# A different slot order for the small steps of a selective-scan stage

## Chip, cores and metric

One core of one Trainium2 chip runs the whole kernel. The metric is device time in microseconds (us). A profile taken by the hardware shows one execution. Its engines are PE (TensorE, matmul), PEld (its weight loads), DVE (VectorE), ACT (ScalarE), POOL (GpSimd) and SP (SyncE, which issues the DMAs).

## The reference

32 rows of 512 tokens pass through a tower with a width of 64: a token embedding with layer norm, a state-space mixer ("mamba") of two layers, a mixture of experts, an attention block and a second mixture of experts. The change touches the two mamba layers alone. Cut to what matters, a layer computes:

```python
h = h + mamba_mixer(rms_norm(h, norm_w[i]), ...)   # 2 layers, H = 64, D = 256, N = 16 states

u, gate = split(h @ inproj_w.T)
u = silu(causal_conv4(u) + conv_b)
dt_r, Bm, Cm = split(u @ xproj_w.T)
dt = softplus(dt_r @ dtproj_w + dtproj_b)
h_t = exp(dt_t * A) * h_(t-1) + (dt_t * u_t) * B_t  # for each of 256 channels and 16 states
y = sum_n(h * C) + u * D_param
return (y * silu(gate)) @ outproj_w.T
```

## The kernel before

The stages run one after another. `mamba_stage` is called once for each layer and takes the 32 rows in order. Channels lie on the partitions, in two halves of 128 (NC = 2), and the 512 tokens lie along the free dimension. Each row is a loop over the 16 states, n = 0 to 15. A written-out program for each engine says in what order it works, and semaphores tie the programs together.

- **DVE**, for state n: two scans of 128x512 (line 872), then the product with C of state n-1 over 128x1024 (`times_c`, line 881). States 0, 4, 8 and 12 have their product made by POOL instead (line 622). For state 15 it comes in state 0 of the next row.
- **POOL**, for state n: `state_input`, the product dt·u·B for the scan (line 612, `m_dBu`). It may be up to 8 states ahead (RING = 8). At the end of a row it makes the step sizes of the next row in a chain: `exact_part` (line 589), `step_sizes` (598), `weighted_u` (604). Only then comes `state_input` of the next row, with the product of state 12 between its states 1 and 2.
- **ACT** makes the decay exp(dt·A) for each scan (line 754). There are 32 of these in a row, i = 0 to 31, two for each state, into three slots in PSUM, so that decay i waits for scan i-3.
- **PE** spreads C of a state over the partitions (`c_row`, line 994, `m_Cb`) and sums the products into `m_Y` (lines 1008 and 1015).

Between these stand the small steps that finish the row before or prepare the next rows. Three tables say in which slot each one goes: `MAMBA_VECTOR` and `MAMBA_TENSOR` by state n, `MAMBA_SCALAR` by decay i. In a slot the step stands behind the scans and `times_c` (DVE), behind the decay (ACT), and behind `c_row` and `sum_state` (PE). The body of the row reads them as follows.

```python
for n in range(NS):                      # DVE
    scan(r, n)
    if n and n - 1 not in ON_POOL:
        times_c(r, n - 1)
    ...
    if back and n == MAMBA_VECTOR["residual"]:
        residual(r - 1)
```

The steps that matter here, each with its lines:

- DVE `gated` (889) multiplies `m_Y` of the row before with its gate. PE's first `sum_state` of the row (state 1) waits for it, and so does `output` (1030), which stands behind that and projects the result into `m_W`. DVE `residual` (893) waits for `output` and adds to the row of `H`.
- ACT `stage_gate` (694) and `activate` (701, Silu) prepare the next row. PE `project_ssm` (962) waits for them. Then come ACT `high_part`, `middle_part`, `low_part` (711 to 722) and PE `take_high`, `take_middle` (967 to 973) and `project_dt0/1` (985), then ACT `softplus0/1` (730, 731), `softplus_exp` (735), `softplus_one` (739) and `softplus_log` (745).
- DVE `rounding_loss` (853 to 856) waits for `softplus_log`. POOL's `exact_part` waits for it, for its second instruction (854).
- ACT `squares` (663), DVE `sum_squares` (848), ACT `inverse_rms` (670, 672) and `normalise` (678) normalise a row that comes two or three rows later. PE `transpose` (937) and ACT `copy_xT` (686) turn it, then PE `project_u0/1` (946) and `project_gate` (954) project it.

Of the kernel before, what the change touches and what calls it, by code (L numbers as in the profile page):

```python
# [86 lines left out]
def token_stage(net, X):  # L87
# [11 lines left out]
    with ExitStack() as ctx:  # L99
# [280 lines left out]
        def _(pe):  # L380
# [9 lines left out]
            for p in range(PAIRS):  # L390
# [10 lines left out]
                last.then_inc(z_ready, 1)  # L401


MAMBA_VECTOR = {"gate_output": 2, "residual": 4, "sum_squares": 10, "rounding_loss": 12}
MAMBA_SCALAR = {"stage_gate": 7, "activate": 9, "high_part": 13, "normalise": 19, "middle_part": 15, "squares": 10,
                "softplus0": 22, "low_part": 17, "softplus1": 23, "softplus_exp": 23, "softplus_one": 25,
                "softplus_log": 25, "copy_xT": 29, "stage_u0": 31, "stage_u1": 31}
MAMBA_TENSOR = {"output": 1, "project_ssm": 2, "take_high": 3, "project_dt0": 3, "take_middle": 3, "project_dt1": 6,
                "skip": 6, "transpose": 11, "project_u0": 11, "project_u1": 11, "project_gate": 15}
RING = 8  # L410
POOL_LAG = 5
LOADED = 4
# [9 lines left out]
def mamba_stage(net, X, layer):  # L422
# [11 lines left out]
    with ExitStack() as ctx:  # L434
# [213 lines left out]
        def _(act):  # L648
# [11 lines left out]
            def squares(r):  # L660

                wait_all(act, act_passed, (ssq_ready, r))
                nc.scalar.activation(sq[:], row(r), ACT.Square).then_inc(sq_ready, 1)
# [25 lines left out]
            def stage(r, pieces):  # L689
                act.wait_ge(silu_done, r)  # L690
                for j in pieces:
                    act.wait_ge(proj_ready, r * 4 + (j + 1))
                    bias = conv_b[:, j:j + 1] if j < NC else 0.0
                    nc.scalar.activation(raw[:, j, :], (W0, W1)[j % 2], ACT.Identity, bias=bias).then_inc(staged, 1)

            def activate(r, k):
                act.wait_ge(staged, r * 4 + 4)
                if not (isinstance(r, int) and r == 0):

                    act.wait_ge(yg_ready, r - 1)  # L700
                nc.scalar.activation(ug[k][:], raw[:], ACT.Silu).then_inc(silu_done, 1)

            def high_part(r, k):
                act.wait_ge(ssm_ready, r + 1)

                act.wait_ge(dt_ps_ready, r * 2)
                if not (isinstance(r, int) and r == 0):

                    act.wait_ge(cb_ready, r * NV - NV)
                act.wait_ge(b_stored, r * 32)  # L710
                nc.scalar.copy(ssm[:], W1)
                nc.scalar.copy(parts[k][:], W1[0:DT0, :]).then_inc(hi_ready, 1)

            def middle_part(r, k):
                m = slice(PART, 2 * PART)
                act.wait_ge(high_taken, r + 1)
                nc.scalar.copy(parts[k][m, :], W1[m, :]).then_inc(mid_ready, 1)

            def low_part(r, k):
                lo = slice(2 * PART, 3 * PART)  # L720
                act.wait_ge(middle_taken, r + 1)
                nc.scalar.copy(parts[k][lo, :], W1[lo, :]).then_inc(lo_ready, 1)
# [24 lines left out]
            def decays(r, k, i):  # L747
                n, c = divmod(i, NC)
                if i == 0:
                    act.wait_ge(dt_ready, r + 1)  # L750

                before = i - SLOTS if i >= SLOTS else max(range(i, NS * NC, SLOTS)) - NS * NC
                act.wait_ge(scan_done, r * (NS * NC) + (SCANS + before + 1))
                nc.scalar.activation(dA[:, i % SLOTS, :], dt[k][:, c, :], ACT.Exp, scale=decay[:, c, n:n + 1]).then_inc(da_ready, 1)  # L754
# [22 lines left out]
            def body(r, k, back, more, norm, far):  # L777
                for i in range(NS * NC):
                    decays(r, k, i)
                    if more and i == MAMBA_SCALAR["stage_gate"]:  # L780
                        stage(r + 1, range(NC, 2 * NC))
                    if more and i == MAMBA_SCALAR["activate"]:
                        activate(r + 1, 1 - k)
                    if far and i == MAMBA_SCALAR["squares"]:
                        squares(r + 3)
                    if more and i == MAMBA_SCALAR["high_part"]:
                        high_part(r + 1, 1 - k)
                    if more and i == MAMBA_SCALAR["middle_part"]:
                        middle_part(r + 1, 1 - k)
                    if more and i == MAMBA_SCALAR["low_part"]:  # L790
                        low_part(r + 1, 1 - k)
# [25 lines left out]
        def _(dve):  # L817
# [25 lines left out]
            def sum_squares(r):  # L843
                dve.wait_ge(sq_ready, r + 1)
                if not (isinstance(r, int) and r == 0):

                    dve.wait_ge(log_var_ready, r)
                nc.vector.reduce_sum(ssq[:], sq[:], axis=AX).then_inc(ssq_ready, 1)

            def rounding_loss(r):  # L850

                dve.wait_ge(log_ready, r + 1)
                nc.vector.scalar_tensor_tensor(W0, W0, -1.0, ex[:, 0], ALU.add, ALU.subtract).then_inc(lost_ready, 1)
                nc.vector.scalar_tensor_tensor(ex[:, 1], W1, -1.0, ex[:, 1], ALU.add, ALU.subtract).then_inc(lost_ready, 1)  # L854
                dve.wait_ge(lost_ready, r * NC + 1)
                nc.vector.tensor_tensor(pos[:, 0], pos[:, 0], W0, ALU.subtract).then_inc(exact0_ready, 1)
# [18 lines left out]
            def times_c(r, n):  # L875
                q, j = r * NS + n, r * NV + place[n]
                dve.wait_ge(scan_done, q * NC + (SCANS + NC))
                dve.wait_ge(cb_ready, j + 1)

                dve.wait_ge(summed, j + 1)  # L880
                nc.vector.tensor_tensor(hC[place[n] % 2][:], hs[n % RING][:], Cb[:].unsqueeze(1).to_broadcast([P, NC, S]),  # L881
                                        ALU.mult).then_inc(hc_ready, 1)

            def gated(r, k):
                dve.wait_ge(summed, r * NV + (CREDIT + NV))
                dve.wait_ge(pool_summed, r * NP + NP)

                dve.wait_ge(out_ready, r)
                nc.vector.tensor_tensor(yg[:], Y[:], gate[k], ALU.mult).then_inc(yg_ready, 1)  # L889

            def residual(r):
                dve.wait_ge(out_ready, r + 1)
                nc.vector.tensor_tensor(row(r), row(r), W0[:, 0:T * D].rearrange("p (t d) -> p t d", d=D),
                                        ALU.add).then_inc(x_done, 1)
# [6 lines left out]
            def body(r, k, back, more, norm, far):  # L901
                for n in range(NS):
# [3 lines left out]
                    if back and n == 0:  # L906
                        times_c(r - 1, NS - 1)
                    if back and n == MAMBA_VECTOR["gate_output"]:
                        gated(r - 1, 1 - k)
                    if back and n == MAMBA_VECTOR["residual"]:  # L910
                        residual(r - 1)
                    if far and n == MAMBA_VECTOR["sum_squares"]:
                        sum_squares(r + 3)
                    if more and n == MAMBA_VECTOR["rounding_loss"]:
                        rounding_loss(r + 1)
# [9 lines left out]
        def _(pe):  # L925
# [70 lines left out]
            def skip_path(r, k):  # L996

                pe.wait_ge(silu_done, r + 1)
                for c in range(NC):
                    nc.tensor.matmul(Y[:, c, :], w_skip[:, c, :], u[k][:, c, :], start=False, stop=False)  # L1000
# [11 lines left out]
            def sum_pool_state(r, n, c):  # L1012
                j = ON_POOL.index(n)
                pe.wait_ge(pool_hc_ready, r * NP + (j + 1))
                last = nc.tensor.matmul(Y[:, c, :], net.ident[:], hC_pool[j % 2][:, c, :], start=False, stop=(n == ON_POOL[-1]))  # L1015
                if c == NC - 1:
                    last.then_inc(pool_summed, 1)
# [33 lines left out]
            def body(r, k, back, more, norm, far):  # L1051
                for n in BY_VECTOR:
# [9 lines left out]
                    if n == NS - 1:  # L1062
                        for c in range(NC):
                            sum_pool_state(r, ON_POOL[-1], c)
                    if n == MAMBA_TENSOR["skip"]:
                        skip_path(r, k)
                    if back and n == MAMBA_TENSOR["output"]:
                        output(r - 1, more)
                    if more and n == MAMBA_TENSOR["project_ssm"]:
                        project_ssm(r + 1, 1 - k)  # L1070
                    if more and n == MAMBA_TENSOR["take_high"]:
                        take_high(r + 1, 1 - k)
                    if more and n == MAMBA_TENSOR["project_dt0"]:
                        project_dt(r + 1, 0)
                    if more and n == MAMBA_TENSOR["take_middle"]:
                        take_middle(r + 1, 1 - k)
# [1215 lines left out]
```

## Time and profile before

| | us |
|---|---|
| median of 3 runs | 5821.57 (5817.5 to 5829.03) |
| profiled execution | 5816.18 |
| span in its trace, first to last instruction | 5814.4 |
| PE busy | 4936.8 (85%) |
| DVE busy | 4616.2 (79%) |
| POOL busy | 3875.5 (67%) |
| ACT busy | 3645.8 (63%) |
| `gated` of the first and the last row (both layers, 64 rows) start at | 319.6 and 3818.9 |

The busy shares are means over stages with different limits. The two mamba layers fill the span from about 262 to 3822 us, and only there do the moved steps run. A row of them takes about 54.4 us. The profiled execution took 5.4 us less than the median of the runs.

### The profile page before, as it was taken

Reading aid. Unit: us, or ns where it says so; the run is one execution under the profiler, and the core shown is the slowest. Engines: PE = TensorE matmul, PEld = TensorE weight load, DVE = VectorE, ACT = ScalarE, POOL = GpSimd, SP = SyncE. Lnnn points to the kernel's source line nnn. Section 1 sums busy time; section 2 is a strip of 40 time slices with the busy share of each in tenths; the row PEclk is TensorE's granted clock in tenths of the full one; section 3 lists DMA queues with packets and bytes.
Section 4 is the critical chain, followed back from the end, with each engine's and each line's share of the span. In section 5 each row is a group of like instructions: output and inputs, shape, how many; then the busy total and the mean of one; then the engine's idle time right before and its main releaser. Section 6 shows DMA issues by size and latency. Waiting matters only on the chain. (4 is left out here: it accounts for less than half of the span.)

```text
span 5814.4 us, 79081 instructions
## 1 busy us (share of the span) xinstructions
PE 4936.8 (85%) x18188; PEld 2225.6 (38%) x18188; DVE 4616.2 (79%) x6613; ACT 3645.8 (63%) x5802; POOL 3875.5 (67%) x2223
## 2 busy tenths in 40 slices
PE   4488888888988678888888888869999777699999
PEld 4233333333333223333333333324444344344443
DVE  7499999999999779999999999965555355555654
ACT  3577777777777477777777777635545466444443
POOL 5599999999999679999999999932222011022222
PEclk7699999999999889999999999989999899899999
DMA  8133323322333223233233223300000000000000
GB/s 227 51 97 95 103 93 96 103 94 96 100 95 98 65 87 102 91 94 102 94 95 103 93 95 100 98 30 5 6 5 5 1 0 0 12 6 5 6 5 7
DMA packets 226191, 386.80 MB, mean 67 GB/s; under 512 B 45592, under 2 KB 50521, under 8 KB 226102
## 3 DMA queue, kind: packets, MB, share of 16 engines
q1 hardware_dynamic: 226102, 385.76, 21.4%
q8 instruction: 38, 0.62, 0.0%
q14 instruction: 51, 0.42, 0.0%
HBM read 374.64 MB, written 11.01 MB: 66 GB/s over the span
## 5 line engine op out<-in xcount | busy, mean ns | idle before, releaser
L872 DVE TENSOR_TENSOR_SCAN m_hs<-m_dA,m_dBu 128x512 f32<-128x512 f32 x2048 | 2367.3, 1206 | 85.3 <-POOL m_dBu L612 54.6
L612 POOL TENSOR_TENSOR m_dBu<-m_dtu,m_Bs 128x1024 f32<-128x1024 f32 x1024 | 2382.3, 2358 | 24.7 <-POOL m_dtu L604 24.2
L754 ACT ACTIVATE m_dA<-m_dt,m_decay 128x512 f32<-128x512 f32 x2048 | 1366.9, 686 | 724.4 <-DVE m_hs L872 723.3
L1008 PE MATMUL m_Y<-m_hC,ident 128*128 128x512 f32 x3072 | 1522.9, 619 | 46.1 <-DVE m_yg L889 46.1
L881 DVE TENSOR_TENSOR m_hC<-m_hs,m_Cb 128x1024 f32<-128x1024 f32 x768 | 920.0, 1198 | 18.3 <-PE m_Cb L994 15.1
L1397 ACT ACTIVATE f_hid<-f_h_ps 128x1024 f32<-128x1024 f32 x512 | 525.1, 1026 | 647.3 <-PE f_h_ps L1726 638.7
L1008 PEld LDWEIGHTS m_Y<-m_hC,ident 128*128 128x128 f32 x3072 | 601.3, 198 | 539.3 <-issue 448.6
L1726 PE MATMUL f_h_ps<-f_xc,f_w1s 64*128 64x512 f32 x2048 | 668.0, 687 | 0.1
L622 POOL TENSOR_TENSOR m_hC_pool<-m_hs,m_Cs 128x1024 f32<-128x1024 f32 x256 | 604.5, 2361 | 30.2 <-PE m_Y L1015 30.2
L1589 DVE TENSOR_TENSOR f_xc<-f_xT,f_c_ps 128x512 f32<-128x512 f32 x384 | 263.6, 686 | 405.3 <-PE f_c_ps L1717 377.2
L994 PE MATMUL m_Cb<-m_parts,m_pick 96*128 96x512 bf16 x768 | 305.2, 397 | 287.5 <-DVE m_hC L881 286.9
L1737 PE MATMUL f_y_ps<-f_hid,f_w2s 128*64 128x512 f32 x2048 | 499.3, 608 | 35.8 <-ACT f_yT L1424 35.8
L1015 PE MATMUL m_Y<-m_hC_pool,ident 128*128 128x512 f32 x1024 | 502.0, 592 | 0.0
L994 PEld LDWEIGHTS m_Cb<-m_parts,m_pick 96*128 96x128 bf16 x768 | 79.1, 103 | 745.8 <-DVE m_hC L881 640.0
L1329 POOL TENSOR_SCALAR f_rstd<-f_total 128x4 f32<-128x4 f32 x32 | 6.2, 193 | 506.1 <-DVE f_total L1612 506.1
L946 PE MATMUL m_W<-m_xT,m_w_u 128*128 128x512 f32 x512 | 243.2, 618 | 95.0 <-ACT m_xT L687 95.0
L1015 PEld LDWEIGHTS m_Y<-m_hC_pool,ident 128*128 128x128 f32 x1024 | 194.3, 190 | 245.3 <-issue 245.3
L1737 PEld LDWEIGHTS f_y_ps<-f_hid,f_w2s 128*64 128x64 f32 x2048 | 131.0, 138 | 404.5 <-issue 225.8
L1726 PEld LDWEIGHTS f_h_ps<-f_xc,f_w1s 64*128 64x128 f32 x2048 | 259.1, 201 | 64.7 <-issue 40.1
L1897 POOL TENSOR_SCALAR a_rstd<-a_total 128x4 f32<-128x4 f32 x32 | 6.2, 193 | 341.1 <-DVE a_total L2004 341.1
L589 POOL TENSOR_TENSOR m_pos<-m_pos,m_ex 128x512 f32<-128x512 f32 x64 | 81.3, 1270 | 183.8 <-DVE m_ex L854 183.8
L1030 PEld LDWEIGHTS m_W<-m_w_out,m_yg 128*128 128x128 f32 x1024 | 153.2, 228 | 52.8 <-issue 48.4
(258 smaller groups left out, 6849.8 us busy)
## 6 DMA issues: line engine op xcount, KB each, us to landing
m_Bs<-m_b_rows SPq DMA_DIRECT2D x1024, 256.0 KB, 3.2
m_Cs<-m_c_rows SPq DMA_DIRECT2D x256, 256.0 KB, 3.4
ids<-in_id_syscall SPq DMA_DIRECT2D x16, 512.0 KB
ids<-in_id_opcode SPq DMA_DIRECT2D x16, 512.0 KB
ids<-in_id_event SPq DMA_DIRECT2D x16, 256.0 KB
ids<-in_id_fault SPq DMA_DIRECT2D x16, 256.0 KB
ids<-in_id_transition SPq DMA_DIRECT2D x16, 256.0 KB
kept_h<-h SPq DMA_DIRECT2D x16, 256.0 KB, 6.9
```

The costliest lines, as they stand in the source:

```text
L612: nc.gpsimd.tensor_tensor(dBu[n % RING][:], dtu[:], Bs[n % LOADED][:].unsqueeze(1).to_broadcast([P, NC, S]), ALU.mult).then_inc(dbu_ready, 1)
L622: nc.gpsimd.tensor_tensor(hC_pool[j % 2][:], hs[n % RING][:], Cs[:, j, :].unsqueeze(1).to_broadcast([P, NC, S]), ALU.mult).then_inc(pool_h ...
L754: nc.scalar.activation(dA[:, i % SLOTS, :], dt[k][:, c, :], ACT.Exp, scale=decay[:, c, n:n + 1]).then_inc(da_ready, 1)
L872: nc.vector.tensor_tensor_scan(hs[n % RING][:, c, :], dA[:, i % SLOTS, :], dBu[n % RING][:, c, :], 0.0, ALU.mult, ALU.add).then_inc(scan_d ...
L881: nc.vector.tensor_tensor(hC[place[n] % 2][:], hs[n % RING][:], Cb[:].unsqueeze(1).to_broadcast([P, NC, S]), ALU.mult).then_inc(hc_ready, 1)
L994: nc.tensor.matmul(Cb[:], pick[:, place[n], :], parts[k][:], start=True, stop=True).then_inc(cb_ready, 1)
L1008: last = nc.tensor.matmul(Y[:, c, :], net.ident[:], hC[place[n] % 2][:, c, :], start=(n == BY_VECTOR[0]), stop=False)
L1015: last = nc.tensor.matmul(Y[:, c, :], net.ident[:], hC_pool[j % 2][:, c, :], start=False, stop=(n == ON_POOL[-1]))
L1397: nc.scalar.activation(hid[i % RING][:], h_ps[i % 2][:], ACT.Relu).then_inc(hid_ready, 1)
L1589: nc.vector.tensor_tensor(xc[p % XC][:], xT[k][:], c_ps[:], ALU.mult).then_inc(xc_ready, 1)
L1726: last = nc.tensor.matmul(h_ps[i % 2][:, h, :], w1[h * D:(h + 1) * D, i, :], xc[p % XC][h * D:(h + 1) * D, :], start=True, stop=True)
L1737: last = nc.tensor.matmul(y_ps[h * D:(h + 1) * D, :], w2[:, i, h, :], hid[i % RING][:, h, :], start=(i == 0), stop=(i == Q - 1))
```

## The change

Only numbers in the three tables change. Every instruction, its shape and its operands stay as they are, and only the place in its engine's order moves. On SP and POOL nothing moves. ACT's `inverse_rms` goes where `softplus_log` goes.

```diff
-MAMBA_VECTOR = {"gate_output": 2, "residual": 4, "sum_squares": 10, "rounding_loss": 12}
-MAMBA_SCALAR = {"stage_gate": 7, "activate": 9, "high_part": 13, "normalise": 19, "middle_part": 15, "squares": 10,
-                "softplus0": 22, "low_part": 17, "softplus1": 23, "softplus_exp": 23, "softplus_one": 25,
-                "softplus_log": 25, "copy_xT": 29, "stage_u0": 31, "stage_u1": 31}
-MAMBA_TENSOR = {"output": 1, "project_ssm": 2, "take_high": 3, "project_dt0": 3, "take_middle": 3, "project_dt1": 6,
-                "skip": 6, "transpose": 11, "project_u0": 11, "project_u1": 11, "project_gate": 15}
+MAMBA_VECTOR = {"gate_output": 2, "residual": 3, "sum_squares": 2, "rounding_loss": 11}
+MAMBA_SCALAR = {"stage_gate": 8, "activate": 8, "high_part": 12, "normalise": 4, "middle_part": 13, "squares": 1,
+                "softplus0": 17, "low_part": 17, "softplus1": 18, "softplus_exp": 20, "softplus_one": 24,
+                "softplus_log": 24, "copy_xT": 27, "stage_u0": 31, "stage_u1": 31}
+MAMBA_TENSOR = {"output": 1, "project_ssm": 1, "take_high": 2, "project_dt0": 3, "take_middle": 3, "project_dt1": 5,
+                "skip": 7, "transpose": 10, "project_u0": 11, "project_u1": 11, "project_gate": 15}
```

## Rows read from the trace of the kernel before

**Rows 1.** Busy time in most of the first mamba layer (windows; PE, PEld, DVE, ACT, POOL).
```profile
320.00:1998.00 1678.00, 1470.18 (x3859) 623.29 (x3858) 1634.20 (x1537) 1221.76 (x1838) 1604.62 (x706) 0.97 0.31 96
```
**Rows 2.** Waits of DVE, first layer (320 to 1998): total us, times, longest.
```profile
DVE m_hs L872 <- POOL m_dBu L612: 21.0, 20, 1.2
DVE m_hs L872 <- ACT m_dA L754: 9.8, 12, 1.0
DVE m_hC L881 <- PE m_Cb L994: 5.3, 11, 1.0
```
**Rows 3.** Waits of DVE, second layer (2133 to 3819).
```profile
DVE m_hs L872 <- POOL m_dBu L612: 32.6, 30, 1.3
DVE m_hC L881 <- PE m_Cb L994: 9.8, 18, 0.9
```
**Rows 4.** DVE's timeline at two rows' starts: start, length, engine, line, operation, count, wait.
```profile
3061.71 1.22 DVE L889 TENSOR_TENSOR m_yg<-m_Y,m_ug 128x1024 f32<-128x1024 f32 x1
...
3112.71 2.34 DVE L872 TENSOR_TENSOR_SCAN m_hs<-m_dA,m_dBu 128x512 f32<-128x512 f32 x2 [1.25 <-POOL m_dBu L612]
...
3116.07 1.22 DVE L889 TENSOR_TENSOR m_yg<-m_Y,m_ug 128x1024 f32<-128x1024 f32 x1
...
3120.57 2.33 DVE L872 TENSOR_TENSOR_SCAN m_hs<-m_dA,m_dBu 128x512 f32<-128x512 f32 x2
```
**Rows 5.** Timeline of POOL at the end of the row that starts at 3116.07.
```profile
3150.72 1.27 POOL L589 TENSOR_TENSOR m_pos<-m_pos,m_ex 128x512 f32<-128x512 f32 x1 [1.22 <-DVE m_ex L854]
3152.16 2.36 POOL L598 TENSOR_TENSOR m_dt<-m_pos,m_log_ex 128x1024 f32<-128x1024 f32 x1 [0.17 <-POOL m_pos L589]
3154.60 2.37 POOL L604 TENSOR_TENSOR m_dtu<-m_dt,m_ug 128x1024 f32<-128x1024 f32 x1
...
3164.26 6.97 POOL L612 TENSOR_TENSOR m_dBu<-m_dtu,m_Bs 128x1024 f32<-128x1024 f32 x3
```
**Rows 6.** Timeline of DVE in states 10 to 12 of the same row.
```profile
3142.31 0.41 DVE L848 TENSOR_REDUCE m_ssq<-m_sq 128x4 f32<-128x256 f32 x1
3142.64 2.33 DVE L872 TENSOR_TENSOR_SCAN m_hs<-m_dA,m_dBu 128x512 f32<-128x512 f32 x2
3144.89 1.20 DVE L881 TENSOR_TENSOR m_hC<-m_hs,m_Cb 128x1024 f32<-128x1024 f32 x1
...
3149.36 0.69 DVE L853 SCALAR_TENSOR_TENSOR m_W<-m_W,m_ex 128x512 f32<-128x512 f32 x1
```
**Rows 7.** Timeline of ACT there: `softplus_one` and `softplus_log`.
```profile
3144.88 1.04 ACT L739 ACTIVATE m_W<-m_ex 128x1024 f32<-128x1024 f32 x1
3145.94 1.28 ACT L745 ACT_TABLE_LOAD   x1
3147.23 1.02 ACT L745 ACTIVATE m_log_ex<-m_W 128x1024 f32<-128x1024 f32 x1
```
**Rows 8.** Timeline of PE around `gated` of the same row.
```profile
3116.21 0.39 PE L994 MATMUL m_Cb<-m_parts,m_pick 96*128 96x512 bf16 x1 [1.20 <-DVE m_hC L881]
3117.35 1.98 PE L1008 MATMUL m_Y<-m_hC,ident 128*128 128x512 f32 x4 [0.74 <-DVE m_yg L889]
3119.17 1.89 PE L1030 MATMUL m_W<-m_w_out,m_yg 128*128 128x64 f32 x16
```
**Rows 9.** Timeline of DVE and PE in another row.
```profile
3007.55 1.22 DVE L889 TENSOR_TENSOR m_yg<-m_Y,m_ug 128x1024 f32<-128x1024 f32 x1
...
3011.39 2.82 PE L1030 MATMUL m_W<-m_w_out,m_yg 128*128 128x64 f32 x16
```
**Rows 10.** Line 1030 in two of 62 windows behind `gated` (PE, PEld, clock, DMA).
```profile
431.01:433.21 2.20, 0.46 (x5) 0.79 (x5) 0.59 0.69 218
...
3119.07:3121.27 2.20, 1.89 (x16) 1.75 (x15) 1.00 0.66 229
```
**Rows 11.** Timeline of ACT in states 2 to 5: `stage_gate` and `activate`.
```profile
3115.04 1.08 ACT L694 ACTIVATE m_raw<-m_W 128x512 f32<-128x512 f32 x2 [0.39 <-PE m_W L954]
...
3120.46 1.91 ACT L701 ACTIVATE m_ug<-m_raw 128x2048 f32<-128x2048 f32 x1
```

## The prediction

> **What bounds the kernel now.** I read the page first (its busy shares hide the stages), then the busy times of a mamba layer alone, then who waits for whom there, then one row on each engine's timeline. In the layer DVE is busy for 1634.2 of 1678 us and POOL for 1604.6 [rows 1]. Both are nearly full, and a gain can only come from DVE's waits. The scans wait for 21.0 + 9.8 us in one layer and 32.6 us in the other, 63.4 us in all, or 1.02 us in each of the 62 rows that follow a layer's first one [rows 2, 3]. On the timeline it is one event a row: the scan of state 2 waits for POOL's input, 1.25 us in the row shown [rows 4]. `times_c` waits for C another 5.3 + 9.8 = 15.1 us [rows 2, 3].
>
> Why is that input late? POOL waits in turn, 1.22 us at `exact_part`, for DVE's `rounding_loss` [rows 5]. So there is a ring. `rounding_loss` lets POOL start at 3150.72. Behind it stand 1.27, 2.36 and 2.37 us for the step sizes, two inputs, the product of state 12, and then the third input, first of the three that start at 3164.26 and take 6.97 together [rows 5]. It ends at about 3166.6, 15.9 us after the start of the chain, and then scan 2 may go. Each engine waits once a row for the other. The two `gated` are 3116.07 - 3061.71 = 54.36 us apart [rows 4]. Without its own wait DVE's row is 54.36 - 1.25 = 53.1 us and POOL's is 54.36 - 1.22 = 53.1 us too.
>
> **The change, part by part.** No instruction is added or removed and no DMA is moved, so the sum holds waits alone.
>
> *`rounding_loss` from state 12 to 11.* One state of DVE is two scans, 3144.89 - 3142.64 = 2.25 us by their starts, and a `times_c`, half of 3149.36 - 3144.89 - 2.25, 1.11 us [rows 6]; together 3.36 us. POOL's release comes that much earlier against scan 2. POOL itself was only 1.22 us from being ready, so its chain starts 1.2 us earlier, not 3.36. That about covers the wait of scan 2, and the rest is a reserve, which POOL can use only as far as its row (53.1) stays shorter than DVE's. I take all of the 63.4 us as gone. Bounds: 63.4, and nothing if POOL turns out the slower of two equal engines.
>
> *Is the logarithm there in time?* `softplus_one` and `softplus_log` move from decay 25 to 24, so they and `rounding_loss` come one and two scans earlier. Count from the end of scan 21. Decay 24 may start at once and holds ACT for some 0.7 us. From the start of line 739 to the end of line 745 it is 3148.25 - 3144.88 = 3.37 us, a table load of 1.28 within [rows 7]. The logarithm is done after 4.1 us. DVE meanwhile does `times_c`, two scans and `times_c`, the same work as lies between the end of the scans at 3144.97 and line 853 at 3149.36, 4.4 us [rows 6]. The margin is 0.3 us; the cost is nothing, hidden by these scans. Each 0.1 us beyond the margin costs 0.1 us a row. `softplus_exp` goes to decay 20, well ahead, and `inverse_rms` stays behind the logarithm, where `rounding_loss` itself covers it.
> The load ends at 3147.22 and the logarithm starts at 3147.23, so a switch of tables costs 1.28 us here [rows 7]. The Trainium skill ("ScalarE: Activation LUTs", What ACT_TABLE_LOAD costs) puts a drain of about 1.38 us on top of every load, some 2.66 us together; this trace doesn't agree. By the row the logarithm makes its slot and the sum stands; by the page it would come 1.1 us late in all 62 rows, 68 us, and the sum would show no gain.
>
> *`residual` from state 4 to 3, `sum_squares` from 10 to 2.* Here I expect the one new wait. `residual` needs PE's `output`, which keeps its place: it ends at 3119.17 + 1.89 = 3121.06, 4.99 us after the start of `gated` [rows 4, 8]. DVE reaches `residual` after `gated`, `sum_squares`, two scans and `times_c`. Without `sum_squares` that is 3120.57 - 3116.07 = 4.50 us [rows 4]; `sum_squares` adds 3142.64 - 3142.31 = 0.33 [rows 6]. Passing the word takes 3117.35 - (3116.07 + 1.22) = 0.06 us [rows 4, 8]. The stall is 4.99 + 0.06 - 4.83 = 0.22 us. Scans 8 and 9 are queued behind it on DVE, which has no other rest, so it adds to the row in full: 62 x 0.22 = 13.6 us.
> Where TensorE runs at its lower clock it is worse. In the row of 3007.55 `output` ends at 3011.39 + 2.82 = 3014.21, 6.66 us after `gated` starts [rows 9]; the stall would be 6.66 + 0.06 - 4.83 = 1.89 us. Of 62 rows 35 have a granted clock of 0.50 to 0.62 at `output` (down to 1.2 GHz) and 27 have 1.00 (2.4 GHz) [rows 10]. What does the engine do before? It idles 1.20 us for `times_c` and 0.74 us for `gated` [rows 8], and some 1.0 to 1.25 us of the former is the very wait of scan 2 that goes. So I expect the lower clock to go from this place too, and take 0.22 for all rows. Bounds: 13.6 us, and 62 x 1.89 = 117 us.
>
> *`project_ssm` from 2 to 1, `activate` from 9 and `stage_gate` from 7 to 8.* On PE `project_ssm` now stands right behind `output`, and `c_row` of state 3 is queued behind it. Today `project_gate` lets `stage_gate` start at 3115.04, 1.03 us ahead of `gated` [rows 4, 11]; with the wait of scan 2 gone it is level with it. Then come 1.08 us, a table load of 1.28 and 1.91 us [rows 7, 11], so Silu is done 4.3 to 4.5 us after `gated` starts, and PE arrives at about 4.8. `c_row` 3 follows after four matmuls, 3119.17 - 3117.35 = 1.8 us for the like four of line 1008 [rows 8], at about 6.6 to 7.0; DVE wants it at 5.05 + 0.5 + 2.25 = 7.8. The cost is nothing, with 0.8 us of cover. If that cover were gone, `times_c` 3 would wait, and all of DVE behind it.
>
> *The other slots* (`high_part` to `softplus1`, `normalise`, `squares`, `copy_xT`, `skip`). Each lies between decays, of which DVE has two in hand, 2.25 us of scans, and none of the new blocks on ACT is clearly longer. Cost nothing. `transpose` in slot 10 no longer runs straight into `project_u`: PE idles for about 1.7 us until `times_c` of state 11 and then has the same work. `c_row` of state 14 still comes about 1.1 us before DVE wants it. At the lower clock `project_u` would take up to 1.7 us more, so 0.6 us of stall where that happens. The 15.1 us that `times_c` waits today stand in rows with lower clock; I take half as gone, -7.5, between -15.1 and +15.
>
> Sum on the profiled execution: 5816.2 - 63.4 + 13.6 - 7.5 = 5758.9. The median of the runs is 5.4 us above that execution: **5764 us**, 1.0% faster.
>
> **Rivals,** all against the median of 5821.6. A measurement of this kernel can tell about 0.2%, 12 us, from no change.
> 1. *The lower clock stays at `output` in 35 rows.* For it: the idle times of rows 8 belong to a row at full clock, so their length alone doesn't decide. Against: the larger one nearly vanishes. 5821.6 - 63.4 + 27 x 0.22 + 35 x 1.89 = 5830, no change that can be told.
> 2. *Slower: `residual` closes a new ring.* All rows at the lower clock at `output`, because a DVE that waits there leaves PE idle next: 5821.6 - 63.4 + 117 = 5875. It decides from a mean stall of (63.4 + 12) / 62 = 1.22 us. Against: 27 rows are at full clock with today's idle times.
> 3. *ACT is late for `rounding_loss`.* A further stop on ACT as long as a table load, 1.28 us, less the margin of 0.3, is 1.0 us a row: 5764 + 62 = 5826, no change. For it: the margin is thin. Against: no step of the block is unmeasured.
>    The drain of the Trainium skill's page on ScalarE would be such a stop (5832); the rows deny it, and it has 0.01 of this rival's chance.
> 4. *POOL sets the pace itself.* Only a wait moves, and POOL's work is as long as DVE's. If it needs 54.1 us once it never rests, the scans go on waiting: 5822 to 5835. Against: its 53.1 us are measured with DVE nearly full.
>
> **How the numbers follow.** My case has 0.68, rival 1 0.13, rival 2 0.09, rival 3 0.05, rival 4 0.05. The likeliest case alone runs from 5745 (63.4 + 15.1 gone, hardly a stall) to 5785 (the lower clock left in a fifth of the rows, 12 x 1.67 = 20 us). To hold the time 8 times in 10 the range goes on to rivals 1 and 3: 5745 to 5833. Faster: my case and the outcomes between it and rivals 1, 3 and 4, 0.73. Within 0.2%: 0.15. Slower: 0.12.
>
> **What would show it.** Right: hardly a wait of line 872 for `m_dBu`; a short wait or none at 589; a new wait of 893 for line 1030 of about 0.2 us in 62 rows; `gated` 53.3 to 53.5 us apart; clock 1.00 at line 1030 in most rows. Wrong: 893 waiting for 1.5 us or more (rivals 1, 2); 853 waiting for line 745 (3); 872 waiting for 612 with POOL at rest nowhere (4); new waits of 881 for line 994 (the slots of PE).

## The result, and the profile after

The changed kernel takes 5743.9 us (median of 5 runs, 5735.75 to 5752.15) against 5817.5 for the kernel before (5 runs): a ratio of 0.987, interval 0.9855 to 0.9884. It is 73.6 us, 1.3%, faster. I had forecast 5764 us from a median of 5821.6, that is 57.6 us less, with a range from 5745; the time lies 1.1 us below it.

The page of the kernel after:

```profile
span 5740.1 us, 79081 instructions
...
PE 4832.3 (84%) x18188; PEld 2166.0 (38%) x18188; DVE 4610.6 (80%) x6613; ACT 3690.4 (64%) x5802; POOL 3877.2 (68%) x2223
```

The same engines do the same work in less time; what went is idle time. Over the first mamba layer after (windows, columns as in rows 1) DVE is busy for all but 8 us of 1640, where it had 44 us free in 1678 [rows 1], and the granted clock is 1.00 where it was 0.97:

```profile
320.00:1960.00 1640.00, 1421.84 (x3849) 599.70 (x3847) 1631.67 (x1537) 1243.62 (x1836) 1606.07 (x706) 1.00 0.31 99
```

The waits of DVE in the second layer of the kernel after (2105 to 3752 us) answer to rows 3:

```profile
DVE H L893 <- PE m_W L1030: 7.9, 31, 0.5
DVE m_yg L889 <- PE m_Y L1015: 5.6, 1, 5.6
DVE m_hC L881 <- PE m_Cb L994: 0.7, 1, 0.7
DVE m_hs L872 <- ACT m_dA L754: 0.4, 2, 0.2
```

The scans' wait for `m_dBu` (32.6 us there) is gone, that for C is down from 9.8 to 0.7 us, and one new wait has come, `residual` for `output`. In the rows behind a layer's first POOL no longer waits for `rounding_loss`. DVE around `gated` in a row of the kernel after:

```profile
2424.23 1.21 DVE L889 TENSOR_TENSOR m_yg<-m_Y,m_ug 128x1024 f32<-128x1024 f32 x1
2425.37 0.41 DVE L848 TENSOR_REDUCE m_ssq<-m_sq 128x4 f32<-128x256 f32 x1
2425.70 2.32 DVE L872 TENSOR_TENSOR_SCAN m_hs<-m_dA,m_dBu 128x512 f32<-128x512 f32 x2
2427.94 1.19 DVE L881 TENSOR_TENSOR m_hC<-m_hs,m_Cb 128x1024 f32<-128x1024 f32 x1
2429.36 0.42 DVE L893 TENSOR_TENSOR H<-H,m_W 128x256 f32 x1 [0.23 <-PE m_W L1030]
```

`residual` starts 5.13 us after `gated` (5.05 was worked out). PE's `output` in the same row:

```profile
2427.32 1.90 PE L1030 MATMUL m_W<-m_w_out,m_yg 128*128 128x64 f32 x16
```

And the end of that row on ACT and DVE, which answers to rows 6 and 7:

```profile
2450.68 1.01 ACT L739 ACTIVATE m_W<-m_ex 128x1024 f32<-128x1024 f32 x1
2451.71 1.28 ACT L745 ACT_TABLE_LOAD   x1
2453.00 1.02 ACT L745 ACTIVATE m_log_ex<-m_W 128x1024 f32<-128x1024 f32 x1
```
```profile
2454.41 0.69 DVE L853 SCALAR_TENSOR_TENSOR m_W<-m_W,m_ex 128x512 f32<-128x512 f32 x1
```

The logarithm ends at 2454.02, 0.39 us before `rounding_loss` starts. Thin as it is, the margin holds in every row: line 853 waits in none of the 62, and all rows but a few near the ends of the layers take 53.23 us. Line 1030 behind `gated` is at the full clock in all 62 windows; these are the first and the last (answers to rows 10):

```profile
324.66:326.86 2.20, 1.89 (x16) 1.75 (x15) 1.00 0.36 123
...
3705.03:3707.23 2.20, 1.89 (x16) 1.75 (x15) 1.00 0.09 31
```

### The profile page after: what moved, and what is told of

The parts are those of the page before. It is cut to its first block and busy times, and to the rows that moved or that the text cites. A ratio compares the mean times of both kernels' runs of the same rounds, so it can differ in the third digit from the quotient of the medians.

```text
span 5740.1 us, 79081 instructions
## 1 busy us (share of the span) xinstructions
PE 4832.3 (84%) x18188; PEld 2166.0 (38%) x18188; DVE 4610.6 (80%) x6613; ACT 3690.4 (64%) x5802; POOL 3877.2 (68%) x2223
## 5 line engine op out<-in xcount | busy, mean ns | idle before, releaser
L754 ACT ACTIVATE m_dA<-m_dt,m_decay 128x512 f32<-128x512 f32 x2048 | 1392.5, 689 | 649.3 <-DVE m_hs L872 637.9
L1008 PE MATMUL m_Y<-m_hC,ident 128*128 128x512 f32 x3072 | 1463.2, 598 | 40.5 <-DVE m_yg L889 40.5
L1008 PEld LDWEIGHTS m_Y<-m_hC,ident 128*128 128x128 f32 x3072 | 583.1, 192 | 505.8 <-issue 414.9
L622 POOL TENSOR_TENSOR m_hC_pool<-m_hs,m_Cs 128x1024 f32<-128x1024 f32 x256 | 603.5, 2357 | 18.5 <-PE m_Y L1015 17.3
L694 ACT ACTIVATE m_raw<-m_W,m_conv_b 128x512 f32<-128x512 f32 x128 | 88.0, 687 | 125.9 <-PE m_W L946 125.9
```

The lines of the kernel that those rows point to most:

```text
L622: nc.gpsimd.tensor_tensor(hC_pool[j % 2][:], hs[n % RING][:], Cs[:, j, :].unsqueeze(1).to_broadcast([P, NC, S]), ALU.mult).then_inc(pool_h ...
L1008: last = nc.tensor.matmul(Y[:, c, :], net.ident[:], hC[place[n] % 2][:, c, :], start=(n == BY_VECTOR[0]), stop=False)
```

## Experiments

All times are medians, and each ratio is to the kernel before on the same chip (5815 to 5819 us). Beside them stands the length of the two mamba layers, from the first to the last `gated` of each, 31 rows twice. It is read from the profile, varies by about 1 us between two executions of one kernel (3294.8 and 3293.9 for the kernel after), and was 1678.6 + 1686.6 = 3365.2 us before.

| kernel | time us | ratio (95% interval) | layers us | rows of 62 with lower clock at `output` |
|---|---|---|---|---|
| after | 5743.9 | 0.987 (0.9855 to 0.9884) | 3294.8 | 0 |
| e1, rounding_loss alone | 6000.8 | 1.0311 (1.0293 to 1.0328) | 3539.3 | 0 |
| e2, chain in new slots | 5865.6 | 1.0079 (1.0062 to 1.0096) | 3408.5 | 0 |
| e3, rounding_loss back | 5836.4 | 1.003 (1.0019 to 1.0042) | 3382.0 | 2 |
| e4, residual back | 5772.4 | 0.9917 (0.9901 to 0.9934) | 3313.3 | 0 |
| e5, residual early alone | 5837.4 | 1.0048 (1.0029 to 1.0067) | 3387.2 | 5 |
| e6, e2 with transpose, copy_xT | 5786.0 | 0.9947 (0.993 to 0.9963) | 3331.7 | 0 |
| e7, ring closed | 5826.0 | 1.0021 (1.0012 to 1.0031) | 3373.5 | 9 |
| e8, first half old | 5738.3 | 0.9868 (0.9852 to 0.9885) | 3287.2 | 0 |
| e9, sum_squares back | 5763.8 | 0.9907 (0.9892 to 0.9922) | 3312.8 | 0 |
| e10, e8 with less idle time | 5725.5 | 0.9841 (0.9828 to 0.9855) | 3277.2 | 0 |
| after, again | 5738.8 | 0.9868 (0.9852 to 0.9883) | 3293.9 | 0 |

**e1. `rounding_loss` alone**, on the kernel before:

```diff
-"rounding_loss": 12   "softplus_one": 25, "softplus_log": 25
+"rounding_loss": 11   "softplus_one": 24, "softplus_log": 24
```

> The kernel before, with rounding_loss in state 11 and softplus_one and softplus_log at decay 24, and nothing else. Theory (ring and margin): the ring opens, the scans' wait for m_dBu goes (about 64 us, and some 0.1 us more per wait), but softplus1 and softplus_exp still stand at decay 23 and hold decay 24 back, so that the logarithm is about 1.7 us late and DVE waits at line 853 in each of 62 rows, 105 us; together about +35 us, 5850. Rival (the slot of rounding_loss alone makes the gain, the others are along for the ride): about 5745 and no wait at 853.

Measured 6000.8 us, 3.1% slower, far beyond both. Waits of DVE in its first layer (328 to 2096):

```profile
DVE m_W L853 <- ACT m_log_ex L745: 48.5, 30, 1.9
DVE m_hs L872 <- ACT m_dA L754: 43.7, 26, 2.5
DVE m_hC L881 <- PE m_Cb L994: 30.4, 34, 1.1
```

The ring did open (612 stands in no wait), and 853 waits 1.6 us a row, near the 1.7 that I had worked out. But two waits that I had not worked out are larger together: in most rows a scan waits up to 2.5 us for its decay and the products for C another 1.0, both late in the row. The rival is refuted: the slot of `rounding_loss` alone is worth less than nothing.

**e2. The chain in new slots**, on the kernel before; the start of the row, the transposes and `copy_xT` stay:

```diff
+"rounding_loss": 11
+"stage_gate": 8, "activate": 8, "high_part": 12, "middle_part": 13, "softplus0": 17, "softplus1": 18,
+"softplus_exp": 20, "softplus_one": 24, "softplus_log": 24
+"project_ssm": 1, "take_high": 2, "project_dt1": 5, "skip": 7
```

> The kernel before, with rounding_loss in state 11 and the chain of the next row's steps (stage_gate to softplus_log, and PE's project_ssm, take_high, project_dt1, skip) in the new slots; residual, sum_squares, squares, normalise, transpose and copy_xT stay. Theory: all of the gain is here and the new wait at 893 is not: rows of about 53.1 us, no wait of 872 for 612, granted clock full at line 1030, about 5735. Rival (the early sum_squares, normalise, transpose or copy_xT carry part of the gain): clearly above 5744.

My theory failed here: 5865.6 us, slower than before, where I had expected 5735. Its waits in the first layer (324 to 2028):

```profile
DVE m_hs L872 <- ACT m_dA L754: 36.4, 35, 1.5
DVE m_hC L881 <- PE m_Cb L994: 27.1, 29, 1.0
```

There is no wait at 853 and none for 612, as expected. In their place stand two others in nearly every row: 0.96 us before scan 9, 6.7 us after `gated`, for its decay, and 0.92 us before `times_c` of state 14 for C. Slots that I had costed at nothing decide these.

**e6. e2 with the transposes too.**

```diff
+"transpose": 10   "copy_xT": 27
```

> The kernel of e2_ring_only with transpose in 10 and copy_xT at decay 27 as well; residual, sum_squares, squares and normalise stay in their old slots. Theory: the waits of 881 for 994 (0.92 us in state 14) and of 872 behind it (1.5 us) in e2 came from transpose and copy_xT standing behind the earlier rounding_loss; they go. The wait of scan 9 for its decay behind Silu (0.96 us, 6.7 us behind gated) stays, since residual and sum_squares are not ahead of it: rows of about 54.0 us, 5800. Rival (both waits of e2 have the chain's ACT slots as their cause): no change from e2, 5865.

Measured 5786.0 us (5800 expected), rows of 53.89 (54.0 expected). Waits in the first layer (321 to 1985):

```profile
DVE m_hs L872 <- ACT m_dA L754: 29.1, 30, 1.1
DVE m_hC L881 <- PE m_Cb L994: 0.5, 1, 0.5
```

The wait for C went and with it the wait of the scan behind it; from e2 to e6 it is 80 us. An earlier `rounding_loss` needs `transpose` and `copy_xT` to move with it, or `project_u` keeps PE from `c_row` of state 14.

**e4. `residual` back** in state 4, on the kernel after.

```diff
-"residual": 3
+"residual": 4
```

> The kernel after, with residual back in state 4. Theory: the wait of 893 for 1030 (0.23 us in 56 rows and more) goes and nothing else changes: 8 to 14 us less than the kernel after, about 5732. Rival: residual's slot matters for nothing behind it, since another wait takes its place: 5744.

Measured 5772.4 us: not 8 to 14 us less but 28.5 more than the kernel after. Of these, 18.5 us lie in the layers (3313.3 to 3294.8); the rest lies outside them, where no step was moved. The rival has the mechanism right, another wait in the place of this one, but not the size. DVE and ACT in one row:

```profile
916.50 1.19 DVE L881 TENSOR_TENSOR m_hC<-m_hs,m_Cb 128x1024 f32<-128x1024 f32 x1
917.62 1.21 DVE L872 TENSOR_TENSOR_SCAN m_hs<-m_dA,m_dBu 128x512 f32<-128x512 f32 x1
919.47 1.22 DVE L872 TENSOR_TENSOR_SCAN m_hs<-m_dA,m_dBu 128x512 f32<-128x512 f32 x1 [0.64 <-ACT m_dA L754]
```
```profile
915.52 1.91 ACT L701 ACTIVATE m_ug<-m_raw 128x2048 f32<-128x2048 f32 x1
917.45 1.28 ACT L754 ACT_TABLE_LOAD   x1
918.74 2.67 ACT L754 ACTIVATE m_dA<-m_dt,m_decay 128x512 f32<-128x512 f32 x4
```

With `residual` out of the way DVE reaches scan 9 before ACT has come back from Silu and its second table load. In the kernel after, the 0.3 us that DVE loses at `residual` and the work of `residual` itself give ACT this time. So 0.64 us stands where 0.23 stood. The early `residual` covers Silu at decay 8.

**e9. `sum_squares` back**, on the kernel after.

```diff
-"sum_squares": 2    "squares": 1
+"sum_squares": 10   "squares": 10
```

> The kernel after with sum_squares back in state 10 and squares at decay 10. Theory: sum_squares (0.33 us) was done within the time that residual waits anyway; moved away, 893 waits 0.56 instead of 0.23 us and state 10 is 0.33 us longer, so 62 x 0.33 = 20 us more than the kernel after, 5760 to 5765. Rival (its slot is worth nothing, one order is as good as the other): 5744.

Measured 5763.8, 25 us above the kernel after beside it (5738.8). In the profiles the layers are 18.9 us longer, and 893 waits 17.0 us in the first layer instead of 7.9:

```profile
DVE H L893 <- PE m_W L1030: 17.0, 31, 0.6
```

A row's 0.33 us of work, done while DVE would wait anyway, is worth its full length.

**e3. `rounding_loss` back**, on the kernel after.

```diff
-"rounding_loss": 11   "softplus_one": 24, "softplus_log": 24   "transpose": 10
+"rounding_loss": 12   "softplus_one": 25, "softplus_log": 25   "transpose": 11
```

> The kernel after, with rounding_loss back in state 12, softplus_one and softplus_log at decay 25 and transpose in 11. Theory: the ring closes again, 872 waits about 1 us a row for 612, the idle time of PE ahead of gated comes back and with it the lower clock at line 1030 in a third or more of the rows; there residual waits about 1.9 us: 5800 to 5840. Rival (the clock went up because of PE's own new slots): clock 1.00 at line 1030 in nearly all rows and a time of about 5800 at most, with 893 waiting 0.2 us.

Measured 5836.4 us, within what the theory expected, but not by its mechanism. In the first layer (326 to 2016):

```profile
DVE m_hs L872 <- ACT m_dA L754: 38.9, 31, 1.3
DVE H L893 <- PE m_W L1030: 9.6, 31, 2.1
```

872 waits for 754 here, 1.33 us a row in the second half of it, because `copy_xT` at decay 27 holds ACT until the later transposes are done. It hides the ring (a single wait of 0.4 us for 612), and the clock at `output` is full in 60 rows. The run could not tell the theories apart, so e7 moves `copy_xT` too.

**e7. The ring closed**, the kernel after with the old end of the row.

```diff
-"rounding_loss": 11   "softplus_one": 24, "softplus_log": 24, "copy_xT": 27   "transpose": 10
+"rounding_loss": 12   "softplus_one": 25, "softplus_log": 25, "copy_xT": 29   "transpose": 11
```

> The kernel after with rounding_loss in 12, softplus_one and softplus_log at 25, transpose in 11 and copy_xT at 29: the old end of the row with the new start. Theory: the ring closes and 872 waits about 0.8 to 1.2 us a row for 612 in state 2; PE idles that much longer ahead of gated, the granted clock at line 1030 falls in a part of the rows, and there 893 waits 1.9 us: between 5832 (no row) and 5890 (35 rows). Rival (the clock was raised by PE's new slots at the row's start): the ring closes but the clock stays 1.00, 5832 or less.

Measured 5826.0 us. The ring closes as expected, first layer (321 to 2008):

```profile
DVE m_hs L872 <- POOL m_dBu L612: 23.8, 23, 1.2
DVE H L893 <- PE m_W L1030: 17.8, 31, 2.1
DVE m_hs L872 <- ACT m_dA L754: 6.6, 7, 1.0
```

The clock at `output` falls in 9 rows. In eight of them `residual` waits 1.79 to 1.93 us, as the 1.89 of the prediction, and in the ninth 2.12. One such row, line 1030 in its window and `residual` on DVE:

```profile
595.16:597.37 2.21, 0.44 (x5) 0.78 (x5) 0.59 0.78 222
```
```profile
598.99 0.42 DVE L893 TENSOR_TENSOR H<-H,m_W 128x256 f32 x1 [1.93 <-PE m_W L1030]
```

Opening the ring, with all that belongs to it, is therefore worth 3373.5 - 3294.8 = 78.7 us. The clock part lies between the theory (35 rows) and the rival (none).

**e5. `residual` early alone**, on the kernel before.

```diff
-"residual": 4
+"residual": 3
```

> The kernel before with residual in state 3 and nothing else (sum_squares stays in state 10, so it covers none of the wait). Theory (residual waits for output at whatever clock TensorE has, and the wait adds to the row in full): 893 waits about 0.6 us for 1030 at full clock and about 2.2 us at the lower clock; with the clock as in the kernel before (35 of 62 rows low) 62 rows give 27 x 0.5 + 35 x 2.2 = 90 us, 5908. Rival (DVE waits at scan 2 in any case, so a wait at residual is made up there): 5820 to 5830, with 872's wait for 612 shorter by as much as 893 waits.

Measured 5837.4 us, 0.5% slower; first layer (324 to 2012):

```profile
DVE H L893 <- PE m_W L1030: 18.7, 31, 2.1
DVE m_hs L872 <- POOL m_dBu L612: 18.0, 17, 1.2
DVE m_hs L872 <- ACT m_dA L754: 12.3, 13, 1.0
```

893 waits 0.56 us in 53 of the 62 rows, and 2.1 to 2.75 where the clock is low. The scans wait as much as before (62.9 us in both layers, 63.7 before), so the wait does not come out of the ring's, against the rival. The layers grow by 22 us only, for 43.9 us of waits at 893, because the waits for C went from 15.1 to 1.2 us. But the clock was low at `output` in only 5 rows, not 35, with PE's idle time ahead of `gated` unchanged. The size of one idle time does not say in how many rows the clock falls.

**e8. The first half old**, on the kernel after.

```diff
-"residual": 3   "stage_gate": 8, "activate": 8, "high_part": 12, "middle_part": 13   "project_ssm": 1, "take_high": 2
+"residual": 4   "stage_gate": 7, "activate": 9, "high_part": 13, "middle_part": 15   "project_ssm": 2, "take_high": 3
```

> The kernel after with the row's first half as before: residual 4, stage_gate 7, activate 9, project_ssm 2, take_high 3, high_part 13, middle_part 15; the second half (softplus, logarithm, rounding_loss, transpose, copy_xT) and sum_squares, squares and normalise as after. Theory: Silu stands one decay later again, so scans 8 and 9 have their decays, residual comes when output is done, and no wait is left on DVE but at the ends: rows of about 53.0 us, 5725 to 5732, faster than the kernel after. Rival (the earlier Silu is needed for the earlier logarithm): 853 waits for 745, or 872 for 754, and the time is 5744 or more.

Measured 5738.3 us, no worse than the kernel after. The theory expected 5725 to 5732. The rival's waits did not come: 853 waits in none of the rows, and 872 hardly does. Most rows take 52.98 us, and the list has no wait of DVE in them; only the scan behind `residual` starts 0.15 us late, too little for the list. Eight take 53.44 or 55.04 us: PE idles before `take_high`, its clock falls to half among the light matmuls behind it, and C is late. PE in such a row, and DVE a little later:

```profile
1392.52 1.10 PE L967 MATMUL m_W<-m_ssm,ident 96*96 96x512 f32 x2 [0.93 <-ACT m_parts L712]
...
1394.82 1.51 PE L972 MATMUL m_W<-m_ssm,ident 96*96 96x512 f32 x2
...
1396.97 2.78 PE L1008 MATMUL m_Y<-m_hC,ident 128*128 128x512 f32 x4
```
```profile
1401.17 1.22 DVE L881 TENSOR_TENSOR m_hC<-m_hs,m_Cb 128x1024 f32<-128x1024 f32 x1 [0.35 <-PE m_Cb L994]
```

Four matmuls of line 1008 take 2.78 us there and 1.98 at full clock [rows 8].

**e10. e8 with less idle time.**

```diff
-"high_part": 13, "middle_part": 15
+"high_part": 12, "middle_part": 14
```

> The kernel of e8_first_half_old with high_part at decay 12 and middle_part at 14. In e8 no wait is left in most rows, but in about 11 rows PE fell to the lower clock behind an idle time of 0.93 us before take_high and 881 then waited 0.35 to 1.6 us for 994. Theory (less idle time keeps the clock): take_high comes 0.6 us earlier, PE idles 0.3 us there, the clock stays 1.00 and all rows take 52.98 us, 8 to 10 us less than e8, about 5729. Rival (the light matmuls of take_high and project_dt lower the clock whatever the idle time): the same rows at the lower clock, 5738.

Measured 5725.5 us, the fastest of all, 12.8 us below e8 and 13.3 below the kernel after beside it; in the layers 10.0 us below e8 (8 to 10 expected) and 16.7 below the kernel after. PE before `take_high`, and all that is left of DVE's waits in the first layer (321 to 1958):

```profile
2421.41 1.10 PE L967 MATMUL m_W<-m_ssm,ident 96*96 96x512 f32 x2 [0.17 <-ACT m_parts L712]
```
```profile
DVE m_hC L881 <- PE m_Cb L994: 0.5, 1, 0.5
DVE m_hs L872 <- ACT m_dA L754: 0.3, 2, 0.2
```

The idle time is 0.17 instead of 0.93 us, and rows with 53.44 or 55.04 us are gone. The block of light matmuls is unchanged, so with 0.17 us ahead of it it does not bring the clock down, against the rival. But the idle time alone does not either. In e8 nearly all rows have 0.93 us there, and in over 50 of them the clock stays full. The kernel after idles 0.96 us or more there and keeps the full clock behind it in every row. One of them:

```profile
2433.89 1.10 PE L967 MATMUL m_W<-m_ssm,ident 96*96 96x512 f32 x2 [0.96 <-ACT m_parts L712]
...
2435.04 0.38 PE L994 MATMUL m_Cb<-m_parts,m_pick 96*128 96x512 bf16 x1
```

There `take_high` stands in slot 2, and `c_row` and the four matmuls of line 1008 part it from the other light ones; in e8 all stand together in slot 3. That this is the difference was not tried alone, and the rows differ in length too. The intervals of the two ratios, 0.9828 to 0.9855 and 0.9852 to 0.9883, just touch; the layers in the profiles tell them apart.

**The kernel after, again.**

> The kernel after, unchanged, beside the two others on one chip: 5744, to compare them with it and to see how much its loops (53.23 us a row) and the stages outside them vary.

5738.8 us, rows of 53.23 us as in its first profile. What lies behind the last `gated` took 1995.5 us in the profile of before and 1988.2 and 1992.0 in two of after. Over all the kernels it lies between 1988.2 and 1999.9 with no relation to the change: up to 12 us of a difference between two profiled executions can be this.

## Why the prediction was right, and where it was wrong

**What bounds it: right.** The ring of `rounding_loss`, POOL's chain and scan 2 set the length of the row. With it open the scans' wait fell from 63.4 to under 1 us (result), and closed again it came back with its old size, 63.1 us in both layers (e7).

**The margin of the logarithm: right.** 0.3 us forecast, 0.39 measured. A switch of tables costs 1.28 us in the kernel after too (2451.71 to 2453.00), and rival 3 did not come. The load starts 0.02 us behind the end of `softplus_one`, and the logarithm 0.01 behind the load. So the drain that the Trainium skill ("ScalarE: Activation LUTs", What ACT_TABLE_LOAD costs) adds to every load is not seen here.

**The new wait: right in place, a little small.** 0.22 us forecast. DVE idles 0.23 us, but the starts of 881 and 893 lie 2429.36 - 2427.94 = 1.42 us apart, where without a wait the next start comes after 917.62 - 916.50 = 1.12 (e4), so it loses 0.30. Neighbours on DVE overlap by some 0.08 us and a wait takes that away as well. `output` ended as forecast, 2427.32 + 1.90 - 2424.23 = 4.99 us after the start of `gated`; what was too small is the passing of the word, 0.14 us to the start of `residual` where I had taken 0.06.

**The clock at `output`: right for this kernel, by a reason only half shown.** All 62 rows are at full clock. In every kernel with the ring open, or hidden behind a wait elsewhere, it is full in 60 rows or more, and only with the wait ahead of `gated` did it fall in more (35, 9 and 5 rows). The Trainium skill ("TensorE: Matmul & The Clock Gate", Part 1) has the same direction: slow is the default, and activity ends it. e8 and e10 agree with that direction. What decides between 35, 9 and 5 rows with the same idle time is open.

**The step that failed: the size of the waits that go, above all "I take half as gone, -7.5".** The sum had -63.4 + 13.6 - 7.5 = -57.3 us. The two profiles give -70.4 in the layers (3365.2 to 3294.8), and the medians -73.6. A wait can be measured from start to start: how much later an instruction of DVE starts behind its neighbour than the same pair does where nothing holds it. By this measure, in the layers:

- *`times_c` waiting for C*: -20.3 us for the -7.5 of the sum, 12.8 more. Over the whole kernel the idle time before it fell from 18.3 to 1.6 us (page before, page after):

```profile
L881 DVE TENSOR_TENSOR m_hC<-m_hs,m_Cb 128x1024 f32<-128x1024 f32 x768 | 920.0, 1198 | 18.3 <-PE m_Cb L994 15.1
L881 DVE TENSOR_TENSOR m_hC<-m_hs,m_Cb 128x1024 f32<-128x1024 f32 x768 | 915.5, 1192 | 1.6 <-PE m_Cb L994 1.6
```

  I had myself put these waits down to the lower clock, which I expected to go, and still counted half. That reading fits the trace of before: 21 of the 29 waits of the lists have a granted clock of 0.50 to 0.69 just ahead of them, and seven more lie in rows with 0.50 at `output`.
- *The scans*: -70.0 for -63.4, 6.6 more. A wait that goes gives back the overlap of 0.08 us too, 5 us for some 64 waits. I had no term for it. The rest is spread over starts that are late by too little for the lists.
- *`residual`*: +19.8 for +13.6, 6.2 against me.

That is -70.0 - 20.3 + 19.8 = -70.5 of the -70.4. Beside it the baseline was off: the median that I started from, 5821.6 of 3 runs, is 5817.5 over 5, and those 4.1 us moved forecast and range up by as much. The range's lower end had the C term by its idle time alone, and nothing for the overlap. That the time lies only 1.1 us below it says little by itself, since the baseline moved by more. Of the 20 us by which the forecast missed, 13 are these three terms, 4 the baseline, and 3 lie outside the layers.

**"The other slots cost nothing": right for the kernel after, wrong as a reason.** They are no passengers. e1 shows that the ring's own three numbers cost 182 us by themselves. Going from e2 to e6 shows that `transpose` and `copy_xT` are worth 80 us with them. From e6 (3331.7) to the kernel after (3294.8) another 37 us of the layers come from `residual`, `sum_squares`, `squares` and `normalise`. e4 shows what I had not seen at all: `residual` in state 3, for me only a cost, also covers Silu.

## What to carry to other kernels

When two full engines each wait once a row for the other, follow the ring round to the small step that closes it; the wait to shorten is on the engine that looks less busy. A table of slots is one schedule and not a list of independent gains: move a step together with everything in its engine's order that feeds or follows it, and check every wait that stood behind the old one. Count a wait as its idle time plus the lost overlap of its neighbours.

## What the runs showed of the hardware

The lower clock of TensorE does not follow from one idle time. With some 1.0 to 1.2 and 0.74 us of idle time ahead of it, `output` ran at the lower clock in 35 rows of the kernel before, in 9 of e7 and in 5 of e5. Their rows also differ in length (54.3, 54.4 and 54.7 us in the median); that this decides it is not shown. Before a group of light matmuls 0.93 us brought the clock down in eight rows of e8 and left it full in over 50. In e10 0.17 us before the same group did so in none, and 0.96 us in the kernel after, where the group is split, in none either.

A wait on DVE costs about 0.08 us more than the profile's idle time, since back-to-back instructions start that much before their forerunner ends (in e4 the scan starts at 917.62, and the product before it ends at 916.50 + 1.19 = 917.69).
